# Cross-attention's weights split one piece a period, and products that nobody reads at the entries of the stages

### Which function is being tuned?

```python
# adapter: 8 heads of 20; the last 4 context rows are tokens with an attention of their own
out = (hs + ca_hs2) @ Wout + b_out + residual

def block_forward(x, context, ...):     # 20 heads of 64, DFF = 640
    x = cross_attention(layer_norm(x, g1, be1), layer_norm(x, g1, be1), wq1, wk1, wv1, wo1, bo1) + x
    x = cross_attention(layer_norm(x, g2, be2), context, wq2, wk2, wv2, wo2, bo2) + x
    return geglu_ff(layer_norm(x, g3, be3), w_ff1, b_ff1, w_ff2, b_ff2) + x
```

### What was edited?

The splitting of a piece becomes two functions, `high` and `low`. GpSimd runs them in the steady periods 1 to 4 of self-attention, a piece a period, `high` in slot 5 and `low` in slot 8, in place of the first period. `keep_up(n)` issues n products of the identity with itself (128 columns, float32) into a bank whose contents are not used at that time; nothing reads the result. They stand behind the first transposes of each of the three later stages, in one place more in cross-attention's first period, and, three of them, at the head of each half slot in the adapter's last five slots.

```diff
-    def split_piece(self, engine, n):
+    def operands(self, n):
         rows = (slice(0, P), slice(0, P), slice(0, CDIM), slice(0, CDIM))[n]
...
-        after(engine, self.split, n)
+    def high(self, engine, n):
+        rows, raw, high, _ = self.operands(n)
         engine.wait_ge(self.loaded[n % 2], (n // 2 + 1) * 16)
         self.nc.gpsimd.tensor_copy(high[rows, :], raw[rows, :]).then_inc(self.rounded, 1)
+    def low(self, engine, n):
+        rows, raw, high, low = self.operands(n)
+        low_rows = slice(P // 2, P) if n == 1 else rows
         engine.wait_ge(self.rounded, n + 1)
         self.nc.gpsimd.tensor_tensor(low[low_rows, :], raw[low_rows, :], high[low_rows, :], ALU.subtract).then_inc(self.split, 1)
         engine.wait_ge(self.split, n + 1)
...  # attention, GpSimd's slot
+                if not cross and kind == "steady" and s in (5, 8) and cur[0] <= background.PIECES:
+                    pool.wait_ge(probs_split, cur[0] * RB + (s - SCORE + 1) * ROUNDS)
+                    (background.high if s == 5 else background.low)(pool, cur[0] - 1)
                 if kind == "first":
-                    if not cross and 0 <= s - MAX < background.PIECES:
-                        background.split_piece(pool, s - MAX)
...  # attention, TensorE
+            def keep_up(n):
+                for _ in range(n):
+                    nc.tensor.matmul(pv_bank[:, 0:P], ident[:, :], ident[:, :], start=True, stop=True)
...
                 for r in range(ROUNDS):
+                    if cross and kind == "first" and s == MAX and r == 1:
+                        keep_up(7)
...
             for key in ring.keys["first"][:PRE]:
                 extra("first", 0, key, (0, 0))
+                if key[0] == "ln":
+                    keep_up(5 if cross else 8)
...  # feed-forward, TensorE (into out_bank[0])
             turn(0)
+            keep_up(8)
             run(pe, period)
...  # adapter, TensorE (into max_bank)
                 for step in range(ROUNDS):
+                    if g >= UNITS + MAX:
+                        if step == 0 and g == UNITS + MAX:
+                            pe.wait_ge(max_read, UNITS * ROUNDS)
+                        keep_up(3)
```

More of the change, by code:

```diff
@@ L243, in load @@
         engine.wait_ge(self.first_rows, 2 * 16)
-    def split_piece(self, engine, n):
+    def operands(self, n):
         rows = (slice(0, P), slice(0, P), slice(0, CDIM), slice(0, CDIM))[n]
-        low_rows = slice(P // 2, P) if n == 1 else rows
         high = (self.q[0], self.q[2], self.k[0], self.v[0])[n]
         low = (self.q[1], self.q[2], self.k[1], self.v[1])[n]
-        raw = self.raw[n % 2]
-        after(engine, self.split, n)
+        return rows, self.raw[n % 2], high, low
+    def high(self, engine, n):
+        rows, raw, high, _ = self.operands(n)
         engine.wait_ge(self.loaded[n % 2], (n // 2 + 1) * 16)
         self.nc.gpsimd.tensor_copy(high[rows, :], raw[rows, :]).then_inc(self.rounded, 1)
+    def low(self, engine, n):
+        rows, raw, high, low = self.operands(n)
+        low_rows = slice(P // 2, P) if n == 1 else rows
         engine.wait_ge(self.rounded, n + 1)
@@ L1192, in output, with keep_up @@
                 mm.then_inc(out_filled, 1)
+            def keep_up(n):
+                for _ in range(n):
+                    nc.tensor.matmul(out_bank[0][:, 0:P], ident[:, :], ident[:, :], start=True, stop=True)
             def period(cur, prev, nxt, third):
@@ L2225, in weigh_tokens, with keep_up @@
                 mm.then_inc(filled, 1)
+            def keep_up(n):
+                for _ in range(n):
+                    nc.tensor.matmul(max_bank[:, 0:P], ident, ident, start=True, stop=True)
             def slot(g):
                 for step in range(ROUNDS):
+                    if g >= UNITS + MAX:
+                        if step == 0 and g == UNITS + MAX:
+                            pe.wait_ge(max_read, UNITS * ROUNDS)
+                        keep_up(3)
                     if (p := pair(g, MAX)) is not None:
```

### Where does the old version spend its time?

One profiled execution on the slowest core, in us unless ns is written; L12 is line 12 of the kernel. 1 busy time (PEld: TensorE's weight loads), 2 busy tenths in 40 slices (PEclk: granted clock), 3 DMA queues, 4 the chain that ended last, 5 costly groups with the idle time before them and its releaser, 6 DMA issues. The chain is left out here.

```text
span 1334.6 us, 38542 instructions
## 1 busy us (share of the span) xinstructions
PE 1242.2 (93%) x16252; PEld 1046.7 (78%) x16252; DVE 963.4 (72%) x1792; ACT 780.4 (58%) x1424; POOL 811.6 (61%) x872
## 2 busy tenths in 40 slices
PE   6988888767999999999889999999999999999698
PEld 4766666656998999899768888888888888887588
DVE  6788888745777777777477867776867777776375
ACT  3577776534665666566365656565656666565265
POOL 2587888638654565456436656565656656577465
PEclk9999999868999999999889999999999999999899
DMA  6111100011000000000010000000010000000000
GB/s 135 24 34 38 51 26 2 1 43 43 2 2 2 2 2 2 2 2 2 2 38 2 8 2 8 3 1 9 1 50 2 2 2 2 2 2 2 14 16 26
DMA packets 31989, 20.34 MB, mean 15 GB/s; under 512 B 21415, under 2 KB 30347, under 8 KB 31819
## 3 DMA queue, kind: packets, MB, share of 16 engines
q1 hardware_dynamic: 31819, 17.88, 5.3%
HBM read 16.56 MB, written 1.31 MB: 13 GB/s over the span
## 5 line engine op out<-in xcount | busy, mean ns | idle before, releaser
L553 POOL TENSOR_TENSOR cross_probs_l<-cross_probs 128x1024 f16<-128x1024 f32 x160 | 302.5, 1893 | 52.2 <-ACT cross_probs L638 52.0
L638 ACT ACTIVATE cross_probs<-cross_score 128x1024 f32<-128x1024 f32 x160 | 164.0, 1025 | 187.1 <-PE cross_score L869 187.0
L723 DVE TENSOR_REDUCE cross_top<-cross_max 128x2 f32<-128x1024 f32 x160 | 195.8, 1223 | 64.0 <-PE cross_max L843 64.0
L1649 POOL TENSOR_TENSOR ad_probs_l<-ad_probs 128x1024 f16<-128x1024 f32 x64 | 120.6, 1893 | 61.2 <-ACT ad_probs L1731 60.8
L553 POOL TENSOR_TENSOR self_probs_l<-self_probs 128x1024 f16<-128x1024 f32 x80 | 151.4, 1892 | 1.2 <-ACT self_probs L638 1.2
L889 PEld LDWEIGHTS cross_pv<-cross_v_h,cross_probs 128*128 128x128 bf16 x1280 | 116.4, 98 | 39.3 <-issue 27.0
L638 ACT ACTIVATE self_probs<-self_score 128x1024 f32<-128x1024 f32 x80 | 81.9, 1024 | 111.2 <-PE self_score L869 111.1
L889 PE MATMUL cross_pv<-cross_v_h,cross_probs 128*128 128x65 bf16 x1280 | 134.5, 195 | 7.1 <-POOL cross_probs_l L553 6.2
L890 PE MATMUL cross_pv<-cross_v_l,cross_probs 128*128 128x64 f16 x1280 | 133.2, 194 | 0.0
L891 PE MATMUL cross_pv<-cross_v_h,cross_probs_l 128*128 128x65 bf16 x1280 | 132.8, 193 | 0.0
L869 PE MATMUL cross_score<-cross_qk_h 64*128 64x256 f32 x640 | 120.4, 373 | 0.0
(11 more groups left out here) (448 smaller groups left out, 4605.9 us busy)
## 6 DMA issues: line engine op xcount, KB each, us to landing
ad_ctx_rows<-in_ctx SPq DMA_DIRECT2D x8, 192.0 KB, 3.0
cw_ctx_rows<-in_ctx SPq DMA_DIRECT2D x8, 192.0 KB, 2.5
sw_raw<-in_L_xattn_wq SPq DMA_DIRECT2D x2, 640.0 KB, 7.0
sw_raw<-in_L_xattn_wk SPq DMA_DIRECT2D x2, 640.0 KB, 4.2
sw_raw<-in_L_xattn_wv SPq DMA_DIRECT2D x2, 640.0 KB, 4.0
cw_raw<-in_L_xattn_wq SPq DMA_DIRECT2D x2, 640.0 KB, 4.7
lr_raw<-in_L_xattn_w_ff SPq DMA_DIRECT2D x2, 640.0 KB
out<-x_rows SPq DMA_DIRECT2D x8, 160.0 KB, 1.9
```

The costliest lines, as they stand in the source:

```text
L553: nc.gpsimd.tensor_tensor(probs_l[:, n % PR, :, :].rearrange("p j k -> p (j k)"), whole, whole.bitcast(BF16)[:, 1::2], ALU.subtract).then_ ...
L638: nc.scalar.activation(probs[:, n % PR, :, :].rearrange("p j k -> p (j k)"), score_bank[:, :], ACT.Exp, scale=SCALE).then_inc(exped, 1)
L723: nc.vector.reduce_max(out, scores, AX.X).then_inc(max_read, 1)
L1649: nc.gpsimd.tensor_tensor(probs_l[:, n % PR, :, :].rearrange("p j k -> p (j k)"), whole, whole.bitcast(BF16)[:, 1::2], ALU.subtract).then_ ...
```

### How long did it take before?

| | us |
|---|---|
| median of 3 runs (1337.21 to 1340.58) | 1339.02 |
| the profiled execution | 1336.38 |
| its span | 1334.6 |
| TensorE busy | 1242.2 (93%) |
| VectorE busy | 963.4 (72%) |
| GpSimd busy | 811.6 (61%) |
| ScalarE busy | 780.4 (58%) |

### What was predicted before the run?

TensorE was taken to bound the attentions' steady state, but to wait for other engines at the entries. 6 us (pieces) + 14 (clock) - 4 (products' cost) = 16 us off: 1323 us, between 1312 and 1333 in 8 cases of 10.

### Faster or slower?

Change in run time: -1.0%.

The changed kernel takes 1324.8 us (median of four runs, 1324.16 to 1325.43), against 1338.12 us for the kernel before (median of four): a ratio of 0.990, interval 0.9885 to 0.9914, which is 11.5 to 15.4 us less. The profiled execution took 1325.43 us, its span is 1323.6 us.

The account below looks back on a forecast made before the run.

Parts of the forecast that it names:

- the pieces' move: In self-attention's first period, four pieces hold GpSimd just ahead of maxima TensorE waits 6.5 us for; moving them takes 6 us off.
- The steady periods: In self-attention's steady periods, the pieces' 4.2 us fall where GpSimd has about 14 us idle in 33.4; counted as nothing.
- The products: 58 unread products in four stages: 14 us gained by the higher clock, less 4 us for those not falling into waits.
- The price of one: A 128-column product with the identity takes 0.38 to 0.43 us in these stretches, pipelined perhaps half.
- Cross-attention's entry: With 12 products there, about 12 us of TensorE work at the lower clock would halve; 5 us counted.
- Self-attention's entry: With 8 products there, a shorter stretch of TensorE work at the lower clock would halve; 4 us counted.
- The adapter's 30: 30 products in the adapter, where the other engines' chain limits the clock's gain; 3 us counted.
- The feed-forward's: With 8 products at the feed-forward's entry, a shorter stretch at the lower clock would halve; 2 us counted.
- The way to a slower time: All 58 products on the path, clock still low: 25 us less the pieces' 6, ending at 1358 us; slower had 0.05.

### Why the prediction came out right

The kernel got 13.3 us faster (1338.12 to 1324.8 us), where 16 were forecast; but the terms of the sum were off in both directions: some 4 us too little for the pieces and some 6 too much for the products. That the sum came within 3 us is in part luck.

**The main cause is the pieces' move.** The forecast gave it 6 us, from the 6.5 us in which TensorE waited for GpSimd's maxima. It is about 10 us: with the pieces moved and no product issued, self-attention's first period, from its third to its eighth maximum, fell from 30.45 us (29.94 in a second profile of the unchanged kernel) to 20.13 us, and the whole kernel from 1336.96 to 1328.05 us. With the products alone the first period stayed at 29.46 us. All five kernels with the pieces moved take 19.5 to 20.2 us there. GpSimd had been the limit, busy 25.5 of the 30.45 us, and its four pieces are 4 x 4.15 = 16.6 us of work. The step that was mis-sized was to price the limit by TensorE's waits alone. The waits themselves were priced rightly: TensorE's idle time in that stretch fell from 7.0 to 1.0 us. But while it was held back it also worked at a lower clock, and that time counts as busy: the same 259 records took 23.46 us of it at a mean granted clock of 0.83, and 19.18 us at 1.00. These 4.3 us, which the forecast put at nothing for the pieces, and the 6.0 us of waits are the 10.3.

**The steady periods took the pieces for nothing**, as forecast: from self's eighth maximum to its last pair it is 322.9 us before and after. GpSimd has the same eight steps there, of 1.25 and 2.94 us, but TensorE sets the pace. The Trainium skill's page "GPSIMD Engine Reference", section 3.1, puts a two-operand step at about 2.6 cycles an element; for 1280 elements, at the 1.2 GHz of its section 1, that would be 2.8 us, an estimate from that page, and the trace's 2.94 us is 6% above it.

**The products were sized too high: 10 us net were forecast.** Alone they brought 3.5 us (0.8 to 6.2, from the ratio of 0.9974). The price of one was not the error: the forecast took perhaps half of 0.38 to 0.43 us, and eight in a row took 1.95 us. What they give back was sized too high.

- Cross-attention's entry, 5 us forecast: the stretch at the lower clock was read from one profile. It took 10.38 us there, but 6.8 us with the pieces alone, with the full change less these products, and in a second profile of the unchanged kernel. Nothing of that can be credited to the products. Over the whole stage, from self's last pair to the feed-forward's first instruction, the three profiles with them take 596.5 to 599.2 us and the five without 599.3 to 601.9, so some of the gain may be theirs after all; but the two profiles of the unchanged kernel alone differ there by 2.6 us, and it isn't shown.
- Self-attention's entry, 4 us forecast: beside the moved pieces its eight products gave 2.0 us (14.5 to 12.5 us up to the first maximum), by the clock reaching 1.00 some 4 us earlier; the unchanged kernel took 14.8 and 13.8 us there in its two profiles. This one works as forecast, at half the size or less.
- The adapter's 30, 3 us forecast: they hold the clock up, but to no gain. It had fallen to 0.50 by 258 us, 10 us before the first of them starts; from the adapter's 29th pair to self-attention's first instruction it is then 0.85 to 0.92 in the three kernels that have them and 0.58 to 0.75 in the five without. That stretch takes 21.8 to 22.9 us with them and 20.1 to 22.3 without, for TensorE doesn't set its pace: without them it is busy 12.5 of 20.1 us. The forecast had named the other engines' chain as the limit here, and counted 3 us all the same. Up to self's third maximum it is 39.8 to 41.2 us with them, and 37.3 and 37.4 in the two kernels that have self's eight but not these. It is 39.8 to 41.6 without any product, so that they take back what self's eight brought is likely, not shown.
- The feed-forward's, 2 us forecast: its stage takes 72.8 to 73.3 us with them and 73.3 to 73.5 us without, on average 0.3 us less with them.

The way to a slower time that the forecast named, all products on the path with the clock still low, did not come about: the products alone made the kernel faster.

What stays open is how the 3 us beside the pieces' 10.3 are shared out. The kernels that differ only in products have overlapping intervals, and the unchanged kernel itself ran from 1332.66 to 1341.68 us on one chip. In the traces the untouched first stretch of the adapter differs by 5.5 us (262.1 to 267.6) and cross-attention's stretch above by 3.6 us, so one profile of each can't settle a matter of 3 us.

### What carries over to other kernels?

When a side job of an engine delays the main one, don't price its removal by the waits of the engine that suffers alone: add the busy time that it lost to the lower clock in the same stretch. Here the trace before had 7.0 us of idle time and 23.46 us busy at 0.83, and the 0.17 missing there is 4.0 us; that estimate of 11.0 us, less the 1.0 us of waits that stayed, comes near the measured 10.3. Move such a job to where another engine is busy all the time. Products that hold the clock up pay where TensorE's own work sets the pace, as at self-attention's entry, and not where it waits for others anyway, as in the adapter's last slots. And a stretch at the lower clock should be seen in two profiles of the same kernel before a gain is counted on it.

### What did the runs show of the hardware?

- The clock doesn't fall in the same places in every execution: the same instructions of the unchanged kernel took 10.38 us at a granted clock of 0.53 in one profile and 6.80 us at 1.00 in another.
- The record of the clock seems incomplete: at 39 to 48 us of the profile after, products that took 0.28 us before take 0.41 us with a granted clock of 1.00 on record, and nothing near them was changed. That stretch makes 3.4 of the 4.6 us that this profile lost before the change begins. One such product, in the profile after and in the one before:

```profile
39.45 0.41 PE L2046 MATMUL ad_shared<-ad_wv_h,ad_ctx_l 96*128 96x256 f32 x1
```

```profile
38.52 0.28 PE L2023 MATMUL ad_shared<-ad_wv_h,ad_ctx_l 96*128 96x256 f32 x1
```

- A float32 product of 128 columns with the identity is two records of 0.275 us each at a granted clock of 1.00. They overlap: eight in a row took 1.95 us at self-attention's entry, from 291.0 to 293.0 us.
